# In a three-phase layer kernel, a norm moved to VectorE with the next choice split around the low parts of z, and six w3 products moved ahead of the last pair

## The diff under test

In the first FFN, the products of z's high part with both parts of w3 for chunks 0 to 2 of tile W0 are issued before the pair of chunk 3; the rest of W0 follows that pair. At the start of the third phase, the norm of the next row (f = 5) moves from ScalarE, where it stood ahead of the gelus of f = 4, to VectorE between the low parts of hidden chunks 0 and 1; and for f = 4 each half of the choice for f = 5 moves behind low parts of z that it stood ahead of: the first half behind that of chunk 0 (it stood before that of chunk 1), the second behind that of chunk 1 and a low part of the transposed input (it stood before that of chunk 2).

```diff
--- before.py
+++ after.py
@@ -630,6 +630,29 @@
                     pe.wait_ge(s_obf, free + 1)
                 project(t, bank, use["z_hi"], use["z_lo"], w3_hi, w3_lo, chunk_wait=z_ready)
 
+            def w3_ahead():
+
+                pe.wait_ge(s_w3h, 1)
+                pe.wait_ge(s_w3l, 1)
+                bank = out_bank("W0")
+                for k in range(KC - 1):
+                    pe.wait_ge(s_zh, k + 1)
+                    pe.matmul(bank[:], z_hi[:, k, 0:P], w3_hi[:, k, :], start=(k == 0), stop=False)
+                    pe.matmul(bank[:], z_hi[:, k, 0:P], w3_lo[:, k, :], start=False, stop=False)
+
+            def w3_behind():
+
+                bank = out_bank("W0")
+                for k in range(KC - 1):
+                    pe.wait_ge(s_obf, job_first(f"O{k}") + 1)
+                    pe.matmul(bank[:], z_lo[:, k, 0:P], w3_hi[:, k, :], start=False, stop=False)
+                k = KC - 1
+                pe.wait_ge(s_zh, KC)
+                pe.matmul(bank[:], z_hi[:, k, 0:P], w3_hi[:, k, :], start=False, stop=False)
+                pe.matmul(bank[:], z_hi[:, k, 0:P], w3_lo[:, k, :], start=False, stop=False)
+                pe.wait_ge(s_obf, job_first(f"O{k}") + 1)
+                pe.matmul(bank[:], z_lo[:, k, 0:P], w3_hi[:, k, :], start=False, stop=True).then_inc(s_ob, 1)
+
             def w3_late(f, t):
 
                 free = job_late(f, f"W{t - 2}") if t >= 2 else job_late(f - 1, f"W{t + 2}") if f > B else None
@@ -802,12 +825,13 @@
             hidden(0, 0, None)
             hidden(0, 1, None)
             for c in range(KC):
+                if c == KC - 1:
+                    w3_ahead()
                 experts_out(0, c)
                 if c < 2:
                     hidden(0, c + 2, None)
-            pe.wait_ge(s_w3h, 1)
-            pe.wait_ge(s_w3l, 1)
-            for t in range(NT):
+            w3_behind()
+            for t in range(1, NT):
                 if t == 3:
                     t2(0, 0)
                 w3_tile(0, t, out_bank(f"W{t}"), job_first(f"W{t - 2}") if t >= 2 else None)
@@ -1065,7 +1089,6 @@
                 t1_out(B, c)
             route_exp(1)
             load_table(ACT.Gelu)
-            row_norm(B + 1, 1, xnw)
             for c in range(2):
                 gelu(B, c)
                 hidden_hi(B, c, None)
@@ -1564,6 +1587,8 @@
             select(0, B, 0)
             select(0, B, 1, lambda: gate(1))
             hidden_lo(B, 0)
+            ve.wait_ge(s_rm, 2 * NT)
+            normalise(B + 1, 1)
             hidden_lo(B, 1)
             for f in range(B, 2 * B):
                 for c in range(KC):
@@ -1573,9 +1598,11 @@
                         elif c == 0:
                             ve.wait_ge(s_x2, 16 * NT * B)
                         w3_add(f - 1, c, job_late(f - 1, f"W{c}"), out_bank(f"W{c}"))
-                    if f + 1 < 2 * B and c in (1, 2):
+                    if f > B and f + 1 < 2 * B and c in (1, 2):
                         select(f + 1 - B, f + 1, c - 1)
                     z_split(f, c, x_bank[c])
+                    if f == B and c == 0:
+                        select(1, f + 1, 0)
                     if c == 0 and f > B:
                         xt_split(f, KC - 1)
                         if f + 1 < 2 * B:
@@ -1583,6 +1610,8 @@
                             normalise(f + 1, f + 1 - B)
                     if c >= 1 and f + 1 < 2 * B:
                         xt_split(f + 1, c - 1)
+                    if f == B and c == 1:
+                        select(1, f + 1, 1)
                     if c < 2:
                         hidden_lo(f, c + 2)
                     elif f + 1 < 2 * B:
```

## The computation

```python
x = x + 0.5 * ffn(layernorm(x))
x = x + attn(layernorm(x))
x = x + 0.5 * ffn(layernorm(x))

def ffn(x):                      # one choice of experts per row of the batch
    logits = x.reshape(b, -1) @ switch_w.T + switch_b     # 8 experts
    gate, top_idx = top_k(softmax(logits), 2)
    h = gelu(heads(x) @ w1[top_idx] + b1[top_idx])        # 16 heads of 32, same expert for each
    o = h @ w2[top_idx] + b2[top_idx]
    out = x + sum over the two experts of gate * o
    return out @ w3.T + b3

def attn(x):                     # a gated linear recurrence over chunks of 64 tokens
    q, k, v, a, g = split(x @ w_in.T, 5)
    ...
    return y @ w_out.T
```

## Baseline

| what | value |
|---|---|
| median of 3 runs | 561.6 us (561.58 to 561.8) |
| profiled execution | 561.23 us, span 559.4 us |
| TensorE busy | 501.6 us (90%) |
| VectorE busy | 398.1 us (71%) |
| ScalarE busy | 236.4 us (42%) |
| GpSimd busy | 135.6 us (24%) |
| chain that ended last | TensorE 75%, VectorE 7%, issue 6% |

### Its profile

The page is one execution under the profiler, slowest core; times in us unless marked ns, Lnnn a source line. Parts: engine busy times, 40 slices in busy tenths (PEclk is TensorE's granted clock), DMA queues, the critical chain, the costliest instruction groups (busy, mean ns, idle before and its releaser), DMA issues.

```text
span 559.4 us, 9029 instructions
## 1 busy us (share of the span) xinstructions
PE 501.6 (90%) x3372; PEld 358.1 (64%) x3372; DVE 398.1 (71%) x752; ACT 236.4 (42%) x399; POOL 135.6 (24%) x141
## 2 busy tenths in 40 slices
PE   0547999999999999999999999999999838999997
PEld 0534776567686666768666676866667725677776
DVE  4879877986864785786478578648885756888742
ACT  0236654424715332471533347142343437666540
POOL 5140114254012224401222440133332220021220
PEclk9796999999999999999999999999999978999999
DMA  8996004000002000010200000035545042013112
GB/s 338 409 372 256 1 18 153 2 0 1 37 20 94 2 0 2 0 39 20 94 0 0 0 0 37 19 131 196 190 180 200 29 152 76 21 60 110 57 39 94
DMA packets 15939, 48.21 MB, mean 86 GB/s; under 512 B 1184, under 2 KB 1184, under 8 KB 14368
## 3 DMA queue, kind: packets, MB, share of 16 engines
q1 hardware_dynamic: 15904, 47.73, 22.8%
HBM read 39.34 MB, written 8.39 MB: 85 GB/s over the span
## 4 chain that ended last, share of the span: by engine, by line
PE 75%; DVE 7%; issue 6%; SPq 3%; POOL 3%; DMA 3%; ACT 3%; DVEq 0%; POOLq 0%; ACTq 0%
PE bank L738 11%; PE bank L739 11%; PE bank L743 11%; PE bank L414 10%; PE bank L416 9%; PE bank L415 9%; DMA route_w<-in_switch_w 3%; SPq L440 2%; POOL rs L1148 2%; PE bank L573 2%; PE bank L591 2%; PE bank L542 2%; PE bank L649 1%; PE bank L685 1%; PE bank L674 1%
## 5 line engine op out<-in xcount | busy, mean ns | idle before, releaser
L738 PE MATMUL bank<-xh,win_hi 128*128 128x512 f32 x300 | 133.7, 446 | 0.0
L739 PE MATMUL bank<-xl,win_hi 128*128 128x512 f32 x300 | 118.0, 393 | 0.0
L743 PE MATMUL bank<-xbf,win_lo 128*128 128x512 bf16 x312 | 85.2, 382 | 0.0
L1148 POOL TENSOR_TENSOR rs<-ms,neg_half 128x16 f32<-128x16 f32 x16 | 49.9, 3117 | 144.1 <-ACT ms L957 144.1
L738 PEld LDWEIGHTS bank<-xh,win_hi 128*128 128x128 f32 x300 | 56.4, 188 | 21.0 <-issue 3.2
L739 PEld LDWEIGHTS bank<-xl,win_hi 128*128 128x128 f32 x300 | 56.5, 188 | 11.1
L1135 POOL TENSOR_TENSOR xa<-xa,tables 128x512 f32<-128x512 f32 x28 | 36.8, 1331 | 67.7 <-DVE x L1375 50.2
L414 PE MATMUL bank<-w_hi,z_hi 128*128 128x512 f32 x128 | 51.8, 405 | 0.3 <-DVE z_lo L1368 0.3
L416 PE MATMUL bank<-w_hi,z_lo 128*128 128x512 f32 x128 | 50.1, 391 | 0.0
L415 PE MATMUL bank<-w_lo,z_hi 128*128 128x512 f32 x128 | 50.1, 391 | 0.0
L743 PEld LDWEIGHTS bank<-xbf,win_lo 128*128 128x128 bf16 x312 | 25.5, 98 | 35.5 <-issue 21.2
(11 more groups left out here) (198 smaller groups left out, 1017.2 us busy)
## 6 DMA issues: line engine op xcount, KB each, us to landing
raw<-in_w_in SPq DMA_DIRECT2D x4, 1280.0 KB, 11.1
route_w<-in_switch_w SPq DMA_DIRECT2D x4, 1280.0 KB, 5.3
route_w<-in_switch_w SPq DMA_DIRECT2D x9, 512.0 KB, 14.7
xa<-in_x SPq DMA_DIRECT2D x4, 1024.0 KB, 5.6
route_w<-in_switch_w SPq DMA_DIRECT2D x2, 2048.0 KB, 15.6
out<-x SPq DMA_DIRECT2D x16, 256.0 KB, 2.0
x_dram<-x1p SPq DMA_DIRECT2D x12, 256.0 KB, 2.1
xa<-x_dram SPq DMA_DIRECT2D x3, 1024.0 KB, 5.7
```

What stands on the lines that cost most here:

```text
L738: pe.matmul(bank[:], win_hi[:, c, r, k, :], xh[:, k, :], start=(k == 0), stop=False)
L739: pe.matmul(bank[:], win_hi[:, c, r, k, :], xl[:, k, :], start=False, stop=False)
L743: mm = pe.matmul(bank[:], win_lo[:, c, r, k, :], xbf[:, k, :], start=False, stop=(k == KC - 1))
L1148: pool.tensor_tensor(rs[:], ms[:], neg_half[:], ALU.pow).then_inc(s_rs, 1)
```

## A guess before measuring

TensorE was taken to bound the kernel except where phases begin, where it waits for chains through ScalarE and VectorE. The third phase's 2.1 us, with 0.0 from the first FFN, gave 561.6 - 2.1 = 559.5 us, range 558.7 to 560.7.

## Timing with the edit

Change in run time: -0.47%.

| | before | after |
|---|---|---|
| median, us | 561.6 (561.21 to 561.8, 5 runs) | 559.44 (558.93 to 560.01, 5 runs) |
| ratio to before | | 0.9953, 95% interval 0.9939 to 0.9968 |
| span of the profiled execution, us | 559.4 | 557.7 |
| VectorE busy, us | 398.1 | 400.2 |
| ScalarE busy, us | 236.4 | 233.6 |

The change makes the kernel faster by about half a per cent. ScalarE loses the 2.8 us of the norm and VectorE gains 2.1.

What follows compares the result with a forecast made beforehand.

Steps and rivals of the forecast that it cites:

- ScalarE's norm held the gelus: Third phase's start: four norm steps keep ScalarE 2.93 us; without them the first hidden chunk comes some 1.2 us earlier.
- The choice held the low parts of z: Third phase: transposes wait 1.90 and 1.06 us behind the choice on VectorE; low parts first, these waits go.
- the third phase's term: Third phase: third low part of z ends near 475.9 instead of 478.4; transposes come about 2.1 us earlier, reaching the end.
- VectorE then works almost without a break: Third phase, from about 462.4: VectorE's norm, low parts and both halves of the choice come to some 13.3 us.
- The first FFN gives nothing: First FFN: six products fill about 0.5 us of idle TensorE, but VectorE's weight split delays reading W0; 0.0, at worst 0.2 us lost.
- The way to slower: Third phase: clock stays lower through three remaining pairs, each about 1.2 us more; time about 563; slower by over 0.2%: 0.05.

## Review

### Why the prediction was right, and how well its terms were sized

The prediction was 559.5 us against a measured 559.44. The main cause is the third phase's first FFN, where TensorE waits for a chain through ScalarE and VectorE: the norm left ScalarE, so the gelus start earlier, and VectorE makes the low parts of z ahead of the next choice, so the transposes behind them start earlier. With this part alone the kernel had 0.9952 of the time before (0.9934 to 0.9971), against 0.9953 (0.9939 to 0.9968) with the whole change.

**ScalarE's norm held the gelus: right.** The prediction gave 1.2 us. The gelus start 1.73 us behind the first hidden product instead of 2.92, 1.19 us earlier. With the norm moved alone the kernel took 0.9968 of the time before (0.9956 to 0.9979), about 1.8 us less of 562.54. In its profiled execution the stretch from the first late hidden product to the first late w3 product was 21.10 us, 0.69 us shorter than in an execution with the third phase as before in which the clock rose at about the same place (21.79 us), and 1.23 us shorter than in one in which it rose later (22.33 us).

**The choice held the low parts of z: right.** The transposes' waits of 1.90 and 1.06 us for low parts of z went. They did not go without a price: after the change TensorE waits 0.89 and 1.28 us for VectorE's low parts of the hidden chunks instead, 0.8 us less in all. With only the choice moved the kernel took 0.997 of the time before (0.9956 to 0.9983), about 1.7 us less. Its stretch was 20.49 us, against 21.79 in the execution of the third phase as before in which the clock rose at about the same place: 1.30 us less. Neither half is the whole gain: with both, the kernel took 559.55 us (559.12 to 560.16) against 560.35 (560.03 to 562.0) with the norm alone and 560.3 (559.3 to 561.38) with the choice alone. They are of about the same size.

**The size of the third phase's term, 2.1 us: within the interval, perhaps on the low side.** The prediction added up VectorE's work from the norm to the third low part of z, and took from its end that the transposes behind it come 2.1 us earlier. The third phase alone gave 0.48% of 562.54, 2.7 us, with an interval of 1.6 to 3.7 us. VectorE's work from the norm to the third low part of z was counted as 13.3 us and took 12.56 (464.03 to 476.59). The norm was taken as four steps of 0.55 us end to end, 2.2 us, and took 1.91: the steps begin 0.46 us apart ((1.91 - 0.54) / 3), each before the one ahead has ended. The Trainium skill says this too, in "VectorE: DVE Perf Modes", under "The DRAIN you can't avoid": an operation that nothing holds starts before the one ahead of it is through. The rest of the 0.7 us is mostly such overlap at the other steps: the first two low parts of z take 0.75 us each, and the next step begins 0.67 and 0.66 us after their start. The claim that VectorE then works almost without a break was right: its waits for ScalarE there fell from 5.4 us to 0.5.

**The two profiles show more, and part of that is the clock.** The stretch from the first late hidden product to the first late w3 product fell by 3.21 us, from 22.33 to 19.12. The same code of the third phase took 21.79 us in an execution with only the first FFN changed. There the granted clock rose to the higher level 8.3 us behind the first hidden product; in the execution before, 9.4 us behind it; after the change, 6.5 us behind it. The busy time of TensorE in the stretch parts the two causes (columns: stretch, length, then busy time with counts of TensorE, weight loads, VectorE, ScalarE and GpSimd, granted clock, DMA share, GB/s), before:

```profile
457.63:479.96 22.33, 16.62 (x72) 10.31 (x73) 16.19 (x41) 18.12 (x31) 0.00 (x0) 0.79 0.28 95
```

and after:

```profile
459.20:478.32 19.12, 15.45 (x72) 9.99 (x72) 17.98 (x46) 15.45 (x27) 0.00 (x0) 0.83 0.34 111
```

The same products took 1.17 us less (16.62 against 15.45), as more of them ran at the higher level, and TensorE stood idle 2.04 us less (5.71 against 3.67), close to the 2.1 us of the prediction. With the norm alone it stood idle 4.45 us and with the choice alone 4.59 us. With a later rise, part of the slower products would have run where TensorE now waits for VectorE, so 1.17 us is the most that the clock gave; the 0.54 us that went with an earlier rise in the code before (22.33 - 21.79) may be taken as the least. The change's own part of the 3.21 us is then some 2.0 to 2.7 us, an estimate from single executions. The ratios, which are taken over many executions, are the better measure. The spans of the two profiled executions differ by only 1.7 us, because the third phase began 1.57 us later in the one after the change (459.20 against 457.63 us); with the choice alone and with the norm alone, where nothing ahead of the third phase is changed, it also began 1.1 and 1.2 us later than before (458.76 and 458.84 us).

**The first FFN gives nothing: right.** Six products ahead of the last pair do fill idle TensorE time, and the pair ends 0.9 us later, as was said. Counted from the start of the first pair of expert products, and with this part alone, the second w3 tile then begins at 12.93 us instead of 13.30. But VectorE's split of the input weights still stands between the last low part of z and its first read of the first w3 tile, which comes at 15.19 us instead of 15.09, and the first transposes at 19.14 instead of 19.04. So the prediction's 0.0, at worst 0.2 us lost, was 0.1. With this part alone the ratio is 1.0006 (0.9992 to 1.002). In the profiled execution after the change the transposes came at 19.91 us; with the third phase's part alone, and so the first FFN's code as before, they came at 19.87. In both, the granted clock stayed at its lower level for 2.7 of the 3 us from 50 to 53 us, ahead of the moved products, against 0.6 us in the execution before.

**The way to slower, a clock that stays low: not seen.** The granted clock was at its full level in the whole stretch from 467 to 469 us after the change, as before. It rose near 465.7, ahead of the pairs of chunks 1 to 3, where the prediction feared that it would stay low.

That the time came out within a tenth of a microsecond says less than it seems: the medians, 561.6 and 559.44, differ by 2.16 us, and the ratio of 0.9953 says 2.6 us. The interval of the ratio covers both.

### What to carry to other kernels

Where TensorE waits at the start of a phase, list what each helper engine does between two of its inputs, and put the work that something waits for ahead of the work for the next row; an idle stretch of another engine (5.4 us here) is the place for what is moved. Work put into an idle stretch of TensorE gains nothing if the reader of its result has a fixed job ahead of the read (a 2.81 us weight split here). Before a shift between two profiles is put down to an edit, look whether it was there ahead of the edit, and compare it with a profile that lacks the edit.

### What was not expected of the hardware

The granted clock of TensorE rises at places that differ between executions of the same instructions. In the first FFN it rose 2.6 to 2.7 us behind the start of the first pair in four executions and 4.5 to 4.6 us behind it in two, with the same products in between, worked out from mean clocks of 0.83 to 0.90 and of 0.55 in the stretch from 50 to 53 us. With the later rise the first transposes came about 0.8 us later (19.87 and 19.91 us against 19.01 to 19.14). This case's traces do not show what decides it. The Trainium skill, in "TensorE: Matmul & The Clock Gate", under "What's actually happening", says that the same kernel can have a different count of slow products from run to run; the rows agree, with rises some 1.9 us apart.
